# Moving sums of a weight matrix between stages, and a last norm in eight PSUM banks, in a two-layer recurrent kernel on eight cores

**Profiler page.** The page is one execution under the profiler, slowest core; times in us unless marked ns, Lnnn a source line. Parts: engine busy times, 40 slices in busy tenths (PEclk is TensorE's granted clock), DMA queues, the critical chain, the costliest instruction groups (busy, mean ns, idle before and its releaser), DMA issues.

```text
span 1019.4 us, 11936 instructions; the slowest of 8 cores (1008.0 to 1019.4 us)
## 1 busy us (share of the span) xinstructions
PE 815.6 (80%) x3974; PEld 383.1 (38%) x3974; DVE 677.9 (66%) x1142; ACT 651.1 (64%) x829; POOL 94.6 (9%) x118
## 2 busy tenths in 40 slices
PE   1476569899796899887999999989999996467760
PEld 1352224444243444333454444435444442333220
DVE  5747659833785288979431688873248989539994
ACT  5678768956686767666495545648745455546651
POOL 0024400010200000111100001120000111000000
PEclk9999879999898999999899999989999998569895
DMA  8994149689977136663400112340002223001111
GB/s 236 350 343 141 62 126 329 217 273 306 288 247 207 43 72 151 127 167 73 114 1 1 11 26 58 62 94 1 2 1 31 49 45 68 26 1 19 23 21 21
DMA packets 41739, 112.93 MB, mean 111 GB/s; under 512 B 4240, under 2 KB 19344, under 8 KB 40400
## 3 DMA queue, kind: packets, MB, share of 16 engines
q1 hardware_dynamic: 31664, 84.91, 26.9%
q0 software_dynamic: 10016, 27.27, 13.6%
HBM read 94.34 MB, written 17.83 MB: 110 GB/s over the span
## 4 chain that ended last, share of the span: by engine, by line
PE 43%; issue 21%; ACT 17%; DMA 7%; DVE 6%; SPq 2%; POOL 1%; DVEq 0%; ACTq 0%; POOLq 0%
PE ps L384 14%; PE ps L420 12%; PE ps L394 10%; PE ps L482 3%; DMA stage<-w2p 3%; DMA w1f<-w1p 2%; ACT stage L920 2%; ACT hq L926 2%; ACT absdump L855 1%; SPq L272 1%; DMA w1f<-l1p 1%; ACT x1n L986 1%; DMA stage<-l1p 1%; ACT xslot L994 1%; ACT w1f L920 1%
## 5 line engine op out<-in xcount | busy, mean ns | idle before, releaser
L420 PE MATMUL ps<-xslot,l1q 128*128 128x512 bf16 x1024 | 235.9, 389 | 40.4 <-ACT l_gt L1055 21.2
L384 PE MATMUL ps<-xslot,w1q 128*128 128x512 bf16 x1024 | 246.0, 396 | 16.1 <-DVE w1q L656 8.6
L394 PE MATMUL ps<-hq,w2q 128*128 128x512 bf16 x768 | 170.5, 380 | 0.0
L420 PEld LDWEIGHTS ps<-xslot,l1q 128*128 128x128 fp8e4 x1024 | 99.6, 100 | 170.4 <-issue 61.8
L384 PEld LDWEIGHTS ps<-xslot,w1q 128*128 128x128 fp8e4 x1024 | 100.6, 101 | 138.9 <-issue 45.6
L926 ACT ACTIVATE hq<-ps,vp 128x512 bf16<-128x512 f32 x128 | 87.7, 693 | 68.1 <-PE ps L384 67.8
L394 PEld LDWEIGHTS ps<-hq,w2q 128*128 128x128 fp8e4 x768 | 75.4, 98 | 91.6 <-issue 1.6
L1048 ACT ACTIVATE l_al<-l_al 128x512 f32<-128x512 f32 x32 | 20.2, 630 | 123.2 <-DVE l_al L705 123.2
L1089 POOL DMA_DIRECT2D outT<-l_c x32 | 28.2, 881 | 586.8 <-DVE l_c L739 586.8
L920 ACT ACTIVATE stage<-stage,scl 128x1024 int32<-128x1024 f32 x51 | 57.3, 1142 | 21.6 <-DMA stage<-w2p 18.5
L694 DVE SCALAR_TENSOR_TENSOR l_z<-ps,scl,rhorow 128x512 f32<-128x512 f32 x32 | 23.8, 743 | 58.5 <-PE ps L420 58.5
(11 more groups left out here) (174 smaller groups left out, 1262.0 us busy)
## 6 DMA issues: line engine op xcount, KB each, us to landing
stage<-w2p SPq DMA_DIRECT2D x58, 512.0 KB, 6.6
w1f<-w1p SPq DMA_DIRECT2D x8, 2048.0 KB, 39.5
w1f<-l1p SPq DMA_DIRECT2D x29, 512.0 KB, 10.5
stage<-l1p SPq DMA_DIRECT2D x25, 512.0 KB, 6.0
outT<-l_c POOLq DMA_DIRECT2D x33, 256.0 KB, 5.0
xtile<-x SPq DMA_DIRECT2D x16, 512.0 KB, 15.4
xring<-xT POOLq DMA_DIRECT2D x27, 256.0 KB, 4.2
outT<-xring POOLq DMA_DIRECT2D x27, 256.0 KB, 3.6
```

The lines of the kernel that those rows point to most:

```text
L384: m = e.matmul(bank(b), w1q[p][:, c * 128:(c + 1) * 128], X[g][:, c, :], start=(c == 0), stop=(c == DC - 1))
L394: m = e.matmul(bank(b), w2q[j][:, c * 128:(c + 1) * 128], hq[j][:], start=(j == 0), stop=(j == J - 1))
L420: m = e.matmul(bank(w), l1q[4 * c + w][:, d * 128:(d + 1) * 128], src[:, d, :], start=(d == 0), stop=(d == DC - 1))
```

**Old kernel.**

| what | value |
|---|---|
| time, median of 3 (lowest to highest) | 1023.09 us (1020.71 to 1023.82) |
| profiled execution: its own time | 1020.95 us |
| profiled execution: span of the slowest core, core 2 | 1019.4 us |
| spans of the 8 cores | 1008.0 to 1019.4 us |
| mean granted TensorE clock of the cores | 0.923 to 0.935 |
| busy: TensorE matmul, VectorE, ScalarE, GpSimd | 815.6, 677.9, 651.1, 94.6 us |
| chain that ended last: TensorE, issue, ScalarE, DMA, VectorE | 43%, 21%, 17%, 7%, 6% of the span |

**Computes.**

```python
xn = _layernorm(x)                                  # the first norm
# L0_attn, S = 2048, shift = 1024
x_shift = x_cat * g + xn * (1 - g)                  # the mix: x_cat is xn rotated by half the sequence
k, v = layernorm(x_shift) @ key_w.T, layernorm(x_shift) @ value_w.T
states = scan(states * exp(time_decay) + exp(-exp(time_first) * k) * v)
s = states @ output_w.T
# L0_ffn, ternary(w): scale = mean(|w|); clip(round(w / scale), -1, 1)
g = silu(gelu(xn @ ternary(W1).T + b1) @ ternary(W2).T + b2)
x = x + s * g
xn = _layernorm(x)                                  # the second norm, in four token groups; the last of them changes
# L1_attn: each token's xn is rounded to 8 bits with scale 127 / max|xn|
x_q = clip(round(xn * (127 / amax)), -128, 127) / (127 / amax)
dt, b_t, c_t = projections of x_q by ternary weights
h = prefix * cumsum(g / prefix_shift); s = h * tanh(c_t)
x = x + s * silu(xn @ (ternary(weight) * scale).T)
```

**Patch.** The six sums of W1 leave the first norm. In the mix ScalarE makes twelve sums (after steps n with n % 5 of 0 or 2) and VectorE four (parts 3, 6, 9 and 12, after steps 8, 15, 22 and 29). The last group's norm gets a program of its own: each of its four tiles has a pair of PSUM banks to itself, statistics with a maximum and a minimum come for all four tiles ahead of any normalizing, ScalarE writes a tile twice (scaled for quantizing, and normalized), VectorE rounds, ScalarE copies the normalized transposes back and VectorE the quantized ones. VectorE's last two epilogue steps of the first layer stand ahead of the tail of the recurrence there. Declarations of semaphores are left out here.

```diff
@@ -96,6 +96,13 @@
         xn1t = at("xn1tok", YT + 2 * 2048, [128, D], BF16)
         qt = at("qtok", YT + 3 * 2048, [128, D], BF16)
+        LG = G - 1
+        xsl = [at("xsl%d" % k, Y + 4096 * k, [128, D], F32) for k in range(2)]
+        xnl = [at("xnl%d" % k, ZU + 4096 * k, [128, D], BF16) for k in range(2)]
+        ql = [at("ql%d" % k, ZU + 4096 * (2 + k), [128, D], BF16) for k in range(2)]
+        dgl = at("diagl", ZU + 4096 * 4, [128, GW], F32)
+        lst = at("lnsmall", ZU + 4096 * 5, [128, 64], F32)
         xr = [at("xring%d" % k, YX + 2048 * k, [128, GW], F32) for k in range(3)]
...
@@ -238,6 +248,9 @@
         def abs_at(p):
             return range(p, p + 1) if p < 4 else range(min(32, 4 + (3 * (p - 4)) // 2), min(32, 4 + (3 * (p - 3)) // 2))
+        AB1 = [i for i in range(16) if i not in (3, 6, 9, 12)]
 
...
@@ -285,7 +298,7 @@
                         e.wait_ge(s_xt, 16)
                     elif k == 2:
-                        e.wait_ge(s_ab1, 16)
+                        e.wait_ge(s_ab1, 12)
                     elif k < 5:
...
@@ -512,9 +525,39 @@
                 omm(g, 6, 6)
                 omm(g, 7, 7)
-            for p in range(J):
-                ln2_at(G - 1, p)
-            e.wait_ge(s_e3, 4 * G)
+            e.wait_ge(s_gate, LG * DC)
+            e.wait_ge(s_silu, G * DC)
+            e.wait_ge(s_t, G * DC)
+            e.wait_ge(s_cast, G * DC)
+            for tt in range(TT):
+                for c in range(DC):
+                    m = e.matmul(ps[:, 1024 * tt + 128 * c:1024 * tt + 128 * (c + 1)], X[LG][:, c, tt * 128:(tt + 1) * 128], identb[:],
+                                 start=True, stop=True)
+                m.then_inc(s_tl, 1)
+            def last_back(tt, q):
+                e.wait_ge(s_xsl, tt + 1)
+                if q:
+                    e.wait_ge(s_bf, tt + 1)
+                    e.wait_ge(s_ql, tt + 1)
+                else:
+                    e.wait_ge(s_xnl, tt + 1)
+                src = (ql if q else xnl)[tt % 2]
+                for c in range(DC):
+                    m = e.matmul(ps[:, 1024 * tt + 128 * c:1024 * tt + 128 * (c + 1)], src[:, c * 128:(c + 1) * 128], identb[:],
+                                 start=True, stop=True)
+                m.then_inc(s_tq if q else s_tf, 1)
+            last_back(0, False)
+            for tt in range(1, TT):
+                last_back(tt, False)
+                last_back(tt - 1, True)
+                if tt == 2:
+                    e.wait_ge(s_bq, 1)
+                    e.matmul(bank(0), onesf[:], dgl[:], start=True, stop=True)._wait_ge(s_dgl, 1).then_inc(s_rhl, 1)
+            last_back(TT - 1, True)
+            e.wait_ge(s_bq, TT)
             e.wait_ge(s_rrow, G)
...
@@ -634,6 +677,10 @@
                     mix_a(n + 1)
                 mix_b(n)
+                if n in (8, 15, 22, 29):
+                    i = (3, 6, 9, 12)[(n - 8) // 7]
+                    e.tensor_reduce(absc[:, i:i + 1], w1all[:, 2048 * i:2048 * (i + 1)], AxX, Alu.add, apply_absolute_value=True)._wait_ge(
+                        s_w1in[i // 2], 16).then_inc(s_ab1d, 1)
                 if a and c in (1, 3, 5):
...
@@ -647,7 +694,8 @@
                 e.reciprocal(wrec[n], wscl[n])._wait_ge(s_c, m).then_inc(s_scd, 1)
 
-            e.wait_ge(s_ab1, 16)
+            e.wait_ge(s_ab1, 12)
+            e.wait_ge(s_ab1d, 4)
             scale("w1", 0, absc[:, 0:16], D * FF, 1e-8, Alu.max)(3)
...
@@ -802,14 +850,70 @@
 
             rec_n = 0
+            def last_norm():
+                for tt in range(TT):
+                    e.bn_stats(bst[:, 12 * tt:12 * tt + 6], bank(2 * tt))._wait_ge(s_tl, tt + 1)
+                    n = dv(e.bn_stats(bst[:, 12 * tt + 6:12 * tt + 12], bank(2 * tt + 1)))
+                    e.tensor_reduce(amx[:, tt:tt + 1], pair(2 * tt), AxX, Alu.max)
+                    e.wait_ge(s_c, n)
+                    m = e.bn_aggr(mv[:, 2 * tt:2 * tt + 2], bst[:, 12 * tt:12 * tt + 12])
+                    m.then_inc(s_stl, 1)
+                    n = dv(e.tensor_reduce(amx[:, 4 + tt:5 + tt], pair(2 * tt), AxX, Alu.min))
+                mean, big, least = mv.rearrange("p (k two) -> p k two", two=2)[:, :, 0], amx[:, 0:4], amx[:, 4:8]
+                am, rec, sr, sb, nm = [amx[:, 8:12], amx[:, 12:16], lst[:, 0:4], lst[:, 4:8], rs4[:, 4:8]]
+                e.wait_ge(s_stl, TT)
+                e.wait_ge(s_c, n)
+                n = dv(e.tensor_sub(big, big, mean))
+                n2 = dv(e.tensor_sub(least, mean, least))
+                e.wait_ge(s_c, n2)
+                n = dv(e.tensor_max(am, big, least))
+                e.wait_ge(s_rsl, 2)
+                n3 = dv(e.scalar_tensor_tensor(nm, mean, -1.0, rs4[:, 0:4], Alu.mult, Alu.mult))
+                e.wait_ge(s_c, n)
+                n = dv(e.tensor_mul(am, am, rs4[:, 0:4]))
+                e.wait_ge(s_c, n)
+                n = dv(e.tensor_scalar(am, am, 1e-5, None, Alu.max))
+                e.wait_ge(s_c, n)
+                n = dv(e.reciprocal(rec, am))
+                e.wait_ge(s_c, n)
+                n = dv(e.tensor_scalar(rec, rec, 127.0, None, Alu.mult))
+                e.wait_ge(s_c, n)
+                e.tensor_mul(sr, rec, rs4[:, 0:4])
+                e.tensor_mul(sb, rec, nm).then_inc(s_scl, 1)
+                n = dv(e.tensor_scalar(am, am, 1.0 / 127.0, None, Alu.mult))
+                e.wait_ge(s_c, n)
+                for tt in range(TT):
+                    m = e.tensor_scalar(dgl[:, 128 * tt:128 * (tt + 1)], identf[:], am[:, tt:tt + 1], None, Alu.mult)
+                m.then_inc(s_dgl, 1)
+            def last_quant(tt):
+                if tt >= 2:
+                    e.wait_ge(s_tq, tt - 1)
+                e.tensor_scalar(ql[tt % 2][:], xsl[tt % 2][:], M23, M23, Alu.add, Alu.subtract)._wait_ge(s_xsl, tt + 1).then_inc(s_ql, 1)
+            def last_q_back(tt):
+                e.tensor_copy(X[QS[LG]][:, :, tt * 128:(tt + 1) * 128], pair(2 * tt).rearrange("p (c t) -> p c t", t=128))._wait_ge(
+                    s_tq, tt + 1).then_inc(s_bq, 1)
             for g in range(1, G + 1):
-                for p in range(J):
+                if g == G:
+                    ep(LG, 6, 6)
+                    ep(LG, 7, 7)
+                    l1_tail(LG - 1, DC - 1, rec_n)
+                    last_norm()
+                    last_quant(0)
+                    for tt in range(1, TT):
+                        last_quant(tt)
+                        last_q_back(tt - 1)
+                    last_q_back(TT - 1)
+                for p in range(J if g < G else 0):
                     if g > 1:
                         if p == 0:
                             l1_tail(g - 2, DC - 1, rec_n)
-                        if g <= G and p == 1:
+                        if p == 1:
                             ep(g - 1, 6, 6)
-                        if g <= G and p == 2:
+                        if p == 2:
                             ep(g - 1, 7, 7)
...
@@ -851,7 +955,7 @@
                     e.wait_ge(s_ow, 1)
                 else:
-                    e.wait_ge(s_ab1, i)
+                    e.wait_ge(s_ab1, AB1.index(i))
                 e.activation(dump[:], w1all[:, 2048 * i:2048 * (i + 1)], Act.Abs, accum_out=absc[:, i:i + 1])._wait_ge(s_w1in[i // 2], 16).then_inc(s_ab1, 1)
...
@@ -875,9 +979,6 @@
                 if q:
                     evac(2 * q - 1)
-                if q >= 5:
-                    abs1(2 * (q - 5))
-                    abs1(2 * (q - 5) + 1)
             evac(15)
...
@@ -894,7 +995,7 @@
                     e.activation(states[:, a * GW:(a + 1) * GW], AT["st"][:], Act.Copy)._wait_ge(s_dp, 4 * a + 4).then_inc(s_stb, 1)
 
-            i1 = 6
+            todo = list(AB1)
             for n in range(32):
...
@@ -902,12 +1003,10 @@
                     e.wait_ge(s_kvm, n - 1)
                 e.activation(sqx[n % 2][:], xs[n % 2][:], Act.Square)._wait_ge(s_xs, n + 1).then_inc(s_sq, 1)
-                if n % 3 == 1 and i1 < 16:
-                    abs1(i1)
-                    i1 += 1
-            while i1 < 16:
-                abs1(i1)
-                i1 += 1
+                if n % 5 in (0, 2) and todo:
+                    abs1(todo.pop(0))
+            for i in todo:
+                abs1(i)
             post(G - 1, 0)
...
@@ -1017,16 +1116,45 @@
             cast(0, 6)
             cast(0, 7)
+            def last_scaled(tt):
+                if tt >= 2:
+                    e.wait_ge(s_ql, tt - 1)
+                e.activation(xsl[tt % 2][:], pair(2 * tt), Act.Identity, scale=lst[:, tt:tt + 1], bias=lst[:, 4 + tt:5 + tt])._wait_ge(
+                    s_scl, 1).then_inc(s_xsl, 1)
+            def last_normed(tt):
+                if tt >= 2:
+                    e.wait_ge(s_tf, tt - 1)
+                e.activation(xnl[tt % 2][:], pair(2 * tt), Act.Identity, scale=rs4[:, tt:tt + 1], bias=rs4[:, 4 + tt:5 + tt]).then_inc(s_xnl, 1)
+            def last_norm_back(tt):
```

(30 more changed lines are left out.)

**After the run.** The edit hardly moved the run time (-0.48%).

The kernel after the change took 1017.87 us (median of 20 runs) where the kernel before took 1023.13 us (median of 20 runs): ratio 0.9952, 95% interval 0.9939 to 0.9966, so about 4.9 us faster.

The account below looks back on a forecast made before the run. Both changed stages were taken to bound the end, the rest hanging behind them in one line. 1023.1 us less 5.3 (sums moved) and 7.7 (last norm) gave 1010.1 us, range 1004 to 1018 us.

Parts of the forecast that it names:

- the 5.3 us of the sums: First norm and mix: net gain of 5.3 us, from a mix starting 9.9 us earlier and running 4.6 us longer.
- The start of the mix: End of first norm: without ScalarE's sums, VectorE holds until 45.96 us; mix starts near 55.7 us, 9.9 us earlier.
- The length of the mix: Mix: gaps on both engines and two buffers absorb most added sums; a third, 4.6 us, counted as longer.
- 13.8 us of added work: Mix: two more ScalarE sums, 4.2 us, and four VectorE sums of 2048 elements, 9.6 us together.
- The last norm: First layer's end: statistics end at 881.7 us, then scalars, ScalarE's passes and tail end at 899 us; gain 7.7 us.
- The fear that it would end slower: Mix loses 3.9 us if all sums fall on its chain, last norm 2.1 us with slow PSUM reductions: 1029 us; chance 0.04.

**Why the prediction was only half right.**

Forecast were 1010.1 us, made of 5.3 us gained by moving the sums of W1 and 7.7 us by the new last norm. The direction was right and the time, 1017.87 us, lies just inside the range of 1004 to 1018 us, but the gain was 4.9 us instead of 13. The main cause of the measured outcome is the last norm: with its new program alone the kernel took 1017.95 us (ratio 0.9950), with the sums moved alone 1023.20 us against 1023.16 us before (ratio 1.0007, 0.9982 to 1.0031). The term of the sum that fails is the 5.3 us of the sums; no gain from them can be seen.

**The start of the mix: 9.9 us earlier forecast, 4.6 us measured. This is the step that failed.** The forecast let ScalarE be free without its sums, then VectorE hold it, then two pairs of tiles follow at their old pace. ScalarE did become free at 40 us, and VectorE's setup and statistics did hold it then, for 4.8 us. But the forecast followed the chain only through those two engines. TensorE makes 7.0 us of setup matmuls in f32 between the transposes of tiles 13 and 14, and VectorE's use of them, 2.2 us, stands in front of its last copy. Before, TensorE did them from 53.7 to 60.7 us while ScalarE was busy with sums until 64.6 us, so they did not set the start of the mix; the one sign of them was a wait of 2.46 us on VectorE, which the forecast passed over. Without the sums they hold the last transposes, and ScalarE waits 5.7 us for those. With the same matmuls two tiles earlier in TensorE's program the mix started at 57.5 us instead of 60.1 us. That returns 2.6 of the 5.3 us that were missing; the other 2.7 us are not shown apart, though in that run the matmuls stand in front of the transposes of tiles 12 and 13 and make them 3 us later.

**The length of the mix: 4.6 us longer forecast, 5.0 us measured.** The size was right by luck: it was a third of 13.8 us of added work, a guess, and the loss is spread otherwise. The four sums on VectorE cost 4.1 us of it: without them the mix fell from 58.0 to 53.9 us, W1's rounding started 5.2 us earlier and the kernel took 1011.16 us. VectorE has idle time in the mix (before the change it was busy for 42 of 56 us on core 0), but a sum of 2.28 us put in front of the next mixed chunk makes that chunk wait, and TensorE with it: the two chunks around the first sum lie 2.9 us apart instead of 0.7 us, and TensorE waited 14.5 us in the mix for mixed chunks, against 10.2 us without the sums (slowest core of each). The steps behind it make up part of that, and each sum leaves about 1.0 us of delay (0.6 to 1.5 us). The page "PSUM — Partial Sum Buffer" of the Trainium skill, section "Engine vs sequencer instructions", says that the queues of ScalarE and VectorE are strictly first in, first out; this trace agrees, the chunk starting at 76.55 us as the sum that began at 74.35 us ends. ScalarE's two more sums, with the new places of all twelve, left 0.9 us at most, though they were counted as 4.2 us of work.

**The net of the two** is +0.4 us by these rows (-4.6 and +5.0), and W1's rounding started at 123.4 us instead of 122.5 us.

**The last norm: 7.7 us forecast, 6.5 us measured** (from VectorE's first reading of the second layer's block before it to that of the block behind it; 6.2 us by TensorE's matmuls). The mechanism held in the trace: statistics for all four tiles at once, then ScalarE without pauses between tiles. What each part of the new program brings was not run apart. Four tiles of statistics took 14.2 us (14.7 us forecast). Longer or later than forecast were three parts. VectorE began them 1.6 us later, counted from the last output matmul of the first layer: its last two epilogue steps now stand in front of the recurrence's tail, and the second waited 1.77 us for the transfer of x that it adds to; the transposes thereby came 1.9 us sooner than before, the statistics 0.4 us later. The scalars between statistics and ScalarE took 2.3 us instead of 1.6 us. ScalarE's twelve passes took 13.4 us instead of 12.5 us. The rest of the tail was 0.7 us shorter. Whether another order of epilogue and tail would give back the 1.6 us was not tried.

**The fear that it would end slower**, by all 13.8 us of sums falling on the mix and by VectorE's reductions out of PSUM taking twice 1.22 us, was half true in the mix, where the loss did eat the gain, and not true in the last norm: a maximum over 1024 elements out of PSUM took 1.20 us, and 1.22 us out of SBUF. The page "VectorE: DVE Perf Modes" of the Trainium skill, section "The perf-mode tier table (the rule you actually need)", gives this reduction one and the same rate wherever its operand lies; the trace agrees.

**The metric.** In the two profiled executions the median core ended 6.6 us earlier and the slowest 4.8 us. That is one execution of each kernel: on average over 17 executions before and 18 after, the median core ended 5.7 us earlier (1015.6 to 1009.9 us) and the slowest 5.0 us (1021.1 to 1016.0 us), and a difference of 0.7 us between the two is not clear of their scatter. The cores drift apart between W1's rounding and the last norm: this stretch took from 707 to 726 us on the cores of the six traces, before and after the change alike. Why was not examined.

**What to carry to other kernels.**

Work that is taken out of one engine's queue uncovers what the other engines did meanwhile: before counting the gain, follow the program order of every engine that feeds the stage, and look for work that stands hidden behind the part that is to go, even where only a short wait of another engine points at it. A filler of 2 us in an engine's idle time is not free because the engine is idle on average; put in front of the next step of a chain with two buffers, four fillers of 2.28 us cost 4.1 us here, nearly half their length. Where a change has two parts, price and run each alone: here one part made the whole gain and the other none that could be seen.

**What the hardware showed that was not expected.**

- Sixteen f32 matmuls with 64 moving columns each are recorded as 32, and took 7.03 us; 16 bf16 matmuls with 128 columns beside them took 1.9 us.
- A reduction of 128 x 1024 f32 by VectorE took 1.20 us from PSUM and 1.22 us from SBUF; one of 128 x 2048 from SBUF 2.28 us.
- The eight cores run the same program, and their spans in the profiled executions lay 11 us (before), 14 us (after) and up to 21 us apart (with the new last norm alone).
